# Order of the tensor engine's work in attention and experts, and who evicts the convolution's banks, in a fused transformer block

## The chip, the cores and the metric

The program runs on one core of a Trainium2 chip. Its engines are TensorE (PE, matrix products into the accumulation memory PSUM), VectorE (DVE), ScalarE (ACT), GpSimd (POOL) and the queue of SyncE (SP), which starts the DMA transfers; each follows its own list of instructions, and semaphores order them among each other. The metric is the device time of one execution, in microseconds (us).

## What is computed

A tensor x of 128 batches x 32 channels x 512 goes through four stages. Each adds something to x that is computed from a style-dependent convolution of x:

```python
x = x + attn0(cond(x, style))     # 32 heads of 16, over the heads of one token
x = x + experts(cond(x, style))   # dense + 8 gated low-rank experts
x = x + latent(cond(x, style))    # latent attention, 32 heads, causal over 32 channels
x = x + signs(cond(x, style))     # three dense layers with weights of +1 and -1

def cond(x, style):               # four layers: same, up, same, down
    for i, typ in enumerate(TYPES):
        s = style @ mw[i].T + mb[i]
        weight = SCALE * w[i] * s[:, None, :, None]
        weight = weight * rsqrt(sum(weight**2) + EPS)
        x = conv(x, weight, typ) + b[i]

def attn0(h):
    q, k, v = (h @ w.T + b for w, b in ...)            # reshaped to (B, S, H, D)
    scores = einsum('bshd,bstd->bsht', q, k) / sqrt(D)
    return einsum('bsht,bstd->bshd', softmax(scores), v)
```

## The kernel before

The rows of x are cut into 32 groups of 128 (4 batches x 32 channels). A stage walks over its groups, one per step, so the program has 128 steps t and one to finish. Each step has a main part for group t and a late part for group t-1. The convolution runs ahead of the stage by superblocks of four groups: its work is spread over a round of four steps, k = t % 4 = 0 to 3, so a stage has 8 rounds.

What stands in which place is written out by hand: `PE_ORDER`, `ACT_ORDER`, `DVE_ORDER` and `POOL_ORDER` hold, for each stage, four tuples of names, one for each k. `fill` puts the convolution's names at the places "1", "2" and "3" of a stage's own order. `slots` turns a tuple into calls, and each engine executes them strictly in that order; a call begins with the semaphore waits of its work. A name with a number is a piece of a longer piece of work (`BV.0` to `BV.3`).

Names of the convolution (lines of the profile on PE): `C1` conv1 (L277), `WA` and `EA` (L293, L319), `WB` (L309) and `EB` (L329, L335) prepare the composed taps of the later layers and the edges; `Y.0` to `Y.2` conv2 to conv4 in one, 112 products in pieces of 32, 32 and 48 (L364); `EC` the edges of it (L347); `CT` turns two groups of the result (L378). On ACT and DVE the same names are the evictions: `C1` (L392, L427) and `Y` four banks each, split between ACT and DVE by `ACT_BANKS`, `WA` (L444, writes `wp`), `EA` (L456 and following, writes `x3e`), and `CT` and `CU`, the high and the low half of the turned groups in `yTs` ("taps", L419 on ACT, L508 on DVE). `CU` writes the buffer of a group whose last projection must be done.

Names of attention: `B1` the projections of queries and keys (L961, 24 products of 128x512), `B2` the scores (L989), `BV` the values' projection (L972, 12 products in four pieces), `B3` the products with the values for the group before (L1010, four pieces of 64 fp32 products of 32x18). DVE: `B1q`, `B1k`, `B1v` evict queries (`qz`), keys (`kd`) and values (`v`), `B2` the maximum and `e`, `BE` turns `e` to `eT`, `B1t` turns queries and keys, `B1w` the values, `B3.0` and `B3.1` (L1100, L1102) divide the heads into `ctxh`, and `B3.2` turns them into `ctxt` (L1109). ACT: `B2` the exponentials, `BY` a reordered copy `yTv` of the taps. `B1.0` waits for `ctxh` of the group before, `BV.0` for `e`, `B3.0` for `eT`, `B3.2` for `ctxh` of `B3.0`, `B2.0` for the values' eviction `v`: they share banks of PSUM.

Names of the experts: `B1` the projection to experts and gates (L590, 128x138), its gates on ACT and DVE (L1213 to L1267), `B2` the turn of the weighted `hw` (L1198) and its split `hwT`, `B3` the product with `wb` (L1203), `BB` the base product (L590, 128x512), `WL` one piece of the latent stage's weights a step (PE, ACT, and L1489 on DVE).

Names of the latent stage: a pair of groups takes two steps and four chunks c = 0 to 3; `Q` the queries (L1569, four parts, of which the third waits until ACT has copied the first, `nope_ready`), `V` the products with the latent (L1618), evicted as `oT` in four high parts and four low ones (L1720 on ACT, L1749 and L1753 on DVE), `O` the output product (L1633), `X` the softmax, `NN` the next pair's projections.

The waits that the moved pieces bring along, in short:

```python
    if slot == "C1":                      # PE
        pe.wait_ge(k.yT_low, max(4 * u - 2, 0))
...
    if slot in ("CT", "CU"):              # ACT
        act.wait_ge(k.y_turned, n + 1)
        act.wait_ge(k.b1_done, max(n - 1, 0))
...
        if part == 0:                     # PE, B1 of attention
            if g >= 2:
                pe.wait_ge(k.ctx_ready, 5 * (g - 2) + 4)
...
        if part == 2:                     # PE, Q of latent
            pe.wait_ge(k.nope_ready, 2 * i + 1)
```

Of the kernel before, what the change touches and what calls it, by code (L numbers as in the profile page):

```python
# [16 lines left out]
GB = P // S  # L17
# [38 lines left out]
ATTN, EXPERTS, LATENT, SIGNS = range(4)  # L56
# [20 lines left out]
def batch_of(kind, quad, col):  # L77
# [5 lines left out]
    else:  # L83
# [34 lines left out]
QK_ATTN = (tuple(f"B1.{j}" for j in range(6)) + tuple(f"B2.{j}" for j in range(4))  # L118
           + tuple(f"B1.{j}" for j in range(6, 12)) + tuple(f"B2.{j}" for j in range(4, 8)))
# [3 lines left out]
    return tuple(f"{name}.{j}" for j in range(lo, hi))  # L123


def pv_attn(*middle):

    return ("BV.0", "B3.0", "BV.1", "B3.1") + middle + ("BV.2", "B3.2", "BV.3", "B3.3")


def fill(order, one=(), two=(), end=()):

    places = {"1": one, "2": two, "3": end}
    return tuple(e for entry in order for e in places.get(entry, (entry,)))


EXPERTS_PE = ("1", "B2", "B1", "B3", "2", "WL", "BB")
SIGNS_PE = ("1", "B3", "B1", "B4", "2", "B5", "B2")
EVEN_LATENT = (("1", "NF.0", "NF.1") + parts("Q0", 0, 3) + ("V3", "Q0.3") + parts("O3", 0, 15) + ("S0",)
               + parts("O3", 15, 24) + ("2",) + parts("Q1", 0, 3) + ("V0", "Q1.3") + parts("O0", 0, 15)  # L140
# [19 lines left out]
EVEN_LATENT_ACT = ("1", "NF.0", "NF.1", "Q0.0", "Q0.1", "V3", "X0", "2", "Q1.0", "Q1.1", "V0", "X1")  # L160
ODD_LATENT_ACT = ("1", "Q2.0", "Q2.1", "V1", "CT", "CU", "X2", "Q3.0", "Q3.1", "V2", "NN.0", "NN.1", "X3")
ACT_ORDER = {
    ATTN: (("B2", "C1", "BY", "WE"), ("B2", "WB", "CT", "CU", "BY", "WE"), ("B2", "BY", "Y", "WE"),
           ("B2", "CT", "CU", "BY", "WE")),
    EXPERTS: (("B2", "C1", "B1", "WL"), ("B2", "WB", "B1", "CT", "WL", "CU"), ("B2", "B1", "WL"),
              ("B2", "Y", "B1", "CT", "WL", "CU")),
    LATENT: (fill(EVEN_LATENT_ACT, ("C1",)), fill(ODD_LATENT_ACT, ("WB",)),
             fill(EVEN_LATENT_ACT, (), ("Y",)), fill(ODD_LATENT_ACT)),
    SIGNS: (("C1", "B3", "B4", "B1", "B2"), ("WB", "B3", "B4", "B1", "CT", "CU", "B2"),
            ("B3", "B4", "B1", "B2"), ("Y", "B3", "B4", "B1", "CT", "CU", "B2")),  # L170
}
# [6 lines left out]
DVE_ORDER = {
    ATTN: (fill(ATTN_DVE, end=("WA", "EA")), fill(ATTN_DVE, ("EB",), ("CT", "EC", "CU")),
           fill(ATTN_DVE), fill(ATTN_DVE, (), ("CT", "CU"))),  # L180
    EXPERTS: (("B2", "C1", "B3", "B1", "WA", "EA", "WL"),
              ("B2", "EB", "B3", "B1", "CT", "EC", "WL", "CU"), ("B2", "B3", "B1", "WL"),
              ("B2", "Y", "B3", "B1", "CT", "WL", "CU")),
    LATENT: (fill(EVEN_LATENT_DVE, ("C1",), ("WA", "EA")), fill(ODD_LATENT_DVE, ("EB",), ("EC",)),
             fill(EVEN_LATENT_DVE, (), ("Y",)), fill(ODD_LATENT_DVE)),
    SIGNS: (("C1", "B4", "WA", "EA", "B5", "B2"), ("EB", "B4", "CT", "EC", "CU", "B5", "B2"),
# [1490 lines left out]
def product(l, part, b):  # L1677

    return l.oT[:, part, :, :, b * S:(b + 1) * S].rearrange("p g h s -> p (g h) s")


def latent_scalar(act, nc, k, l, slot, n, part):
# [47 lines left out]
def latent_vector(dve, nc, k, l, slot, n, part):  # L1730
# [310 lines left out]
def scalar_program(act, nc, k):  # L2041
# [32 lines left out]
def vector_program(dve, nc, k):  # L2074
# [231 lines left out]
```

## Time and profile before

| what | value |
|---|---|
| median of 3 runs | 2731.1 us (2728.57 to 2744.11) |
| profiled execution | 2732.32 us |
| its span, first to last instruction | 2730.2 us |
| PE busy | 2482.0 us (91%) |
| PE weight loads busy | 1845.3 us (68%) |
| DVE busy | 1659.9 us (61%) |
| ACT busy | 717.0 us (26%) |
| POOL busy | 169.4 us (6%) |
| mean granted clock of TensorE | 0.957 |

The stages follow each other: after a preparation of some 65 us attention runs to about 862 us, the experts to about 1258 us, the latent attention to about 2370 us, the sign layers to the end. Shares of the whole run mix them, so they are read stage by stage. Busy time of PE counts pipelined products; where it works back to back it is near 100%. The granted clock is a share of full speed, 1.00 or 0.50 at any moment, and a mean between them over a stretch.

### The profile page before, as it was taken

What the parts mean: (1) busy time and instruction counts of PE and PEld (TensorE: products, weight loads), DVE (VectorE), ACT (ScalarE), POOL (GpSimd) and SP (SyncE); (2) the same over time, 40 slices, a digit from 0 to 9 for tenths busy, and PEclk for the clock granted to TensorE, in tenths of its full rate; (3) what the DMA queues carried; (4) which work ended last, traced back from release to release, by engine and by line L of the source; (5) the groups of instructions that cost most, each with busy time, mean ns of one, the idle gap of its engine ahead of it and who ended that gap; (6) DMA issues with size and microseconds to landing.
All of it is one profiled execution on the core that took longest, in us unless ns stands there. A gap on an engine that the chain in (4) does not pass through costs nothing.

```text
span 2730.2 us, 108479 instructions
## 1 busy us (share of the span) xinstructions
PE 2482.0 (91%) x50288; PEld 1845.3 (68%) x50288; DVE 1659.9 (61%) x3391; ACT 717.0 (26%) x1559; POOL 169.4 (6%) x210
## 2 busy tenths in 40 slices
PE   5988988888887999988999999999999999899998
PEld 3666666666655665556777777777777777767676
DVE  5766666666665555555676767676767676633343
ACT  2222122212112222222222222222222222233333
POOL 1000000000001111110000000000000000000000
PEclk8989888998987999999999999999999999999999
DMA  3111111011012344321222222222222222222211
GB/s 128 38 38 39 54 42 38 23 42 42 27 34 85 118 135 135 134 83 63 80 91 82 83 72 79 93 79 94 79 95 76 98 75 97 95 67 79 63 64 55
DMA packets 104867, 204.33 MB, mean 75 GB/s; under 512 B 8289, under 2 KB 11873, under 8 KB 104161
## 3 DMA queue, kind: packets, MB, share of 16 engines
q1 hardware_dynamic: 104416, 197.39, 21.8%
q8 instruction: 396, 6.49, 1.0%
q14 instruction: 55, 0.44, 0.0%
HBM read 159.62 MB, written 37.75 MB: 72 GB/s over the span
## 4 chain that ended last, share of the span: by engine, by line
PE 74%; DVE 18%; issue 6%; ACT 2%; SPq 0%; DMA 0%; DVEq 0%; ACTq 0%
PE ps L590 13%; PE ps L1633 10%; PE ps L364 9%; PE ps L961 8%; PE ps L1569 6%; PE ps L972 4%; PE ps L277 4%; PE ps L1583 4%; PE ps L1010 3%; PE ps L378 2%; PE ps L989 2%; PE ps L309 2%; DVE qf L1740 2%; PE ps L293 1%; DVE scores L1759 1%
## 5 line engine op out<-in xcount | busy, mean ns | idle before, releaser
L1569 PE MATMUL ps<-qaT,wq 128*128 128x256 f32 x2560 | 336.2, 285 | 25.1 <-DVE qf L1740 19.7
L1569 PEld LDWEIGHTS ps<-qaT,wq 128*128 128x128 f32 x2560 | 313.5, 189 | 58.8 <-DVE qf L1740 29.4
L364 PE MATMUL ps<-x,wm 32*32 32x508 f32 x7168 | 273.0, 607 | 27.4 <-DVE yTs L508 13.9
L1633 PE MATMUL ps<-wvo,oT 128*128 128x512 f32 x1024 | 267.9, 402 | 0.9 <-DVE oT L1749 0.9
L961 PE MATMUL ps<-wqkv_parts,yTs 128*128 128x512 f32 x768 | 217.0, 437 | 21.8 <-DVE ctxh L1102 21.0
L1633 PEld LDWEIGHTS ps<-wvo,oT 128*128 128x128 f32 x1024 | 188.0, 189 | 44.4 <-issue 9.5
L364 PEld LDWEIGHTS ps<-x,wm 32*32 32x32 f32 x7168 | 116.0, 104 | 136.7 <-issue 109.5
L961 PEld LDWEIGHTS ps<-wqkv_parts,yTs 128*128 128x128 f32 x768 | 155.3, 209 | 64.6 <-issue 29.7
L1740 DVE TENSOR_TENSOR qf<-ps,rope_turned 128x512 f32<-128x512 f32 x256 | 162.9, 677 | 24.2 <-PE ps L1569 24.2
L1726 ACT ACTIVATE scores<-scores,rms 128x256 f32<-128x256 f32 x128 | 58.1, 501 | 381.9 <-DVE scores L1768 381.7
L972 PE MATMUL ps<-wqkv_parts,yTv 128*128 128x512 f32 x384 | 138.4, 475 | 12.9 <-DVE e L1090 12.9
L1010 PEld LDWEIGHTS ps<-vT,eT 32*32 32x32 f32 x8192 | 85.7, 112 | 94.7 <-issue 88.2
L590 PE MATMUL ps<-w_parts,yTs 128*128 128x138 f32 (+1 forms) x768 | 149.7, 346 | 0.0
L277 PE MATMUL ps<-xin,w1s 32*32 32x512 f32 x3072 | 118.1, 636 | 25.9 <-DVE yTs L508 13.1
L590 PE MATMUL ps<-wsign,hT 128*128 128x512 f32 x512 | 135.7, 407 | 6.1 <-ACT hT L1936 6.1
L590 PEld LDWEIGHTS ps<-w_parts,yTs 128*128 128x128 f32 x768 | 119.7, 197 | 29.5 <-issue 14.7
L1010 PE MATMUL ps<-vT,eT 32*32 32x18 f32 x8192 | 101.0, 194 | 39.1 <-issue 27.0
L1040 ACT ACTIVATE e<-e 128x512 f32<-128x512 f32 x64 | 40.4, 631 | 355.4 <-DVE e L1090 355.4
L1954 DVE TENSOR_TENSOR hT<-ps,hT 128x512 fp32r<-128x512 f32 x64 | 44.3, 692 | 145.8 <-ACT hT L1936 145.7
L508 DVE TENSOR_TENSOR yTs<-ps,yTs 128x512 fp32r<-128x512 f32 x128 | 86.4, 686 | 74.6 <-ACT yTs L419 74.6
L1759 DVE STREAM_TRANSPOSE scores<-ps 128x256 f32<-128x256 f32 x128 | 49.9, 429 | 134.0 <-PE ps L1583 134.0
L419 ACT CAST yTs<-ps 128x512 fp32r<-128x512 f32 x128 | 71.7, 588 | 222.3 <-PE ps L378 134.5
(228 smaller groups left out, 3915.3 us busy)
## 6 DMA issues: line engine op xcount, KB each, us to landing
wvo_low<-wvo_low SPq DMA_DIRECT2D x64, 1024.0 KB, 5.6
x_after<-xres SPq DMA_DIRECT2D x96, 256.0 KB, 2.9
xin<-x_after SPq DMA_DIRECT2D x24, 1024.0 KB, 5.9
xres<-x_after SPq DMA_DIRECT2D x96, 256.0 KB, 2.6
xin<-x SPq DMA_DIRECT2D x8, 1024.0 KB, 5.5
xres<-x SPq DMA_DIRECT2D x32, 256.0 KB, 2.7
latent_stage<-w_o SPq DMA_DIRECT2D x8, 1024.0 KB, 5.4
out<-xres SPq DMA_DIRECT2D x32, 256.0 KB, 2.0
```

The lines of the kernel that those rows point to most:

```text
L277: mm = nc.tensor.matmul(k.pc[q * S:(q + 1) * S, b, :], k.w1s[rows, g, tap * S:(tap + 1) * S], k.xin[rows, g, tap:tap + D], start=tap == 0, ...
L364: mm = nc.tensor.matmul(k.pc[b * S:(b + 1) * S, g, EDGE:D - EDGE], k.wm[rows, b, near, :], k.x2[rows, b, at:at + IN], start=near == 0, sto ...
L508: nc.vector.tensor_tensor(k.yTs[:, 1, g, :, :].rearrange("p c t -> p (c t)"), k.pc[:, 2 + g, :], k.yTs[:, 0, g, :, :].rearrange("p c t -> ...
L590: mm = nc.tensor.matmul(out, xT[:, xpart, c, :], w[:, wpart, c, :], start=start and m + c == 0, stop=last and m == len(parts) - 1 and c == ...
L961: mm = nc.tensor.matmul(k.pb[:, 2 + j, :], k.yTs[:, xpart, n % 2, c, :], a.w[:, j, wpart, c, :], start=at == 0, stop=at == 3 * KC - 1)
L972: mm = nc.tensor.matmul(k.pb[:, 0, :], a.yTv[:, xpart, n % 2, i % KC, :], a.w[:, 2, wpart, i % KC, :], start=i == 0, stop=i == 3 * KC - 1)
L1010: mm = nc.tensor.matmul(k.pb[q * S:(q + 1) * S, 2 + b, m * D // 2 + i * HV:m * D // 2 + (i + 1) * HV], a.eT[rows, q * C8 + i, :], a.vT[row ...
L1569: mm = nc.tensor.matmul(k.pb[:, 2 + kind, j * T2:(j + 1) * T2], lhsT, rhs, start=m == 0, stop=m == len(factors) - 1)
L1583: mm = nc.tensor.matmul(k.pb[b * S:(b + 1) * S, 2 + r, g * P:(g + 1) * P], l.kT[rows, s, tokens], l.qf[rows, s, :, tokens], start=s == 0, ...
L1633: mm = nc.tensor.matmul(k.pb[:, g, :], l.oT[:, int(kind == 1), g, hp, :], l.wvl[:, hp, :] if kind == 2 else l.wvo[:, 4 * c + hp, :], start ...
L1740: v.tensor_tensor(l.qf[:, 1 + j, 2 * part:2 * part + 2, :].rearrange("p h (m s) -> p (h m) s", s=S), k.pb[:, 3, :].rearrange("p (m s) -> p ...
L1759: v.transpose(l.sc[:, r, :, :, :].rearrange("p g h s -> p (g h) s"), k.pb[:, 2 + r, 0:T2].rearrange("p (n s) -> p n s", s=S)).then_inc(k.s ...
```

## The change

In attention the last pieces of `BV` go behind the last pieces of `B3` (`PV_EVEN` for k=0 and 2, `PV_ODD` for k=1, `PV_TURN` for k=3), `EC` goes to the end of k=1, and `Y.2` goes from the end of k=2 to ahead of `BV.0` in k=3. On DVE `B3.2` goes ahead of `B1v`, and `CU` behind the step's own work; on ACT `Y` goes to k=3 and `BY` ahead of `CU`. In the experts `C1` (k=0) and `Y.0` (k=2) go behind `B1`, and `WL` ahead of the taps on all three engines. In latent attention `ACT_BANKS` becomes 4 and ACT casts three of four parts of `oT`. Nothing is computed otherwise; the number of instructions stays the same.

```diff
-def pv_attn(*middle):
-
-    return ("BV.0", "B3.0", "BV.1", "B3.1") + middle + ("BV.2", "B3.2", "BV.3", "B3.3")
+PV_EVEN = ("BV.0", "B3.0", "BV.1", "B3.1", "BV.2", "B3.2", "B3.3", "BV.3", "3")
+PV_ODD = ("BV.0", "B3.0", "BV.1", "B3.1", "2", "B3.2", "B3.3", "BV.2", "BV.3", "3")
+PV_TURN = ("BV.0", "B3.0", "BV.1", "B3.1", "BV.2", "2", "B3.2", "B3.3", "BV.3", "3")
...
-EXPERTS_PE = ("1", "B2", "B1", "B3", "2", "WL", "BB")
+EXPERTS_PE = ("1", "B2", "B1", "3", "B3", "WL", "2", "BB")
...
-    ATTN: (QK_ATTN + ("C1",) + pv_attn() + ("WA", "EA"),
-           QK_ATTN + ("WB", "EB") + pv_attn("CT", "EC"),
-           QK_ATTN + ("Y.0",) + pv_attn() + ("Y.1", "Y.2"),
-           QK_ATTN + pv_attn("CT")),
+    ATTN: (QK_ATTN + ("C1",) + fill(PV_EVEN, end=("WA", "EA")),
+           QK_ATTN + ("WB", "EB") + fill(PV_ODD, (), ("CT",), ("EC",)),
+           QK_ATTN + ("Y.0",) + fill(PV_EVEN, end=("Y.1",)),
+           QK_ATTN + ("Y.2",) + fill(PV_TURN, (), ("CT",))),
...
-ACT_BANKS = {ATTN: 4, EXPERTS: 2, LATENT: 2, SIGNS: 2}
+ACT_BANKS = {ATTN: 4, EXPERTS: 2, LATENT: 4, SIGNS: 2}
...
-        for b in range(2):
+        for b in range(GB - 1):
...
-        for b in range(2, GB):
+        for b in range(GB - 1, GB):
```

The orders of ACT and DVE are changed by the same kind of edit. PE in attention, the steps k=2 (from the scores on) and k=3, before:

```order
L989 MATMUL ps<-kT,qT 32x32 x64
L364 MATMUL ps<-x,wm 32x508 x32
...
L364 MATMUL ps<-x,wm 32x508 x80
L961 MATMUL ps<-wqkv_parts,yTs 128x512 x12
L989 MATMUL ps<-kT,qT 32x32 x64
L961 MATMUL ps<-wqkv_parts,yTs 128x512 x12
L989 MATMUL ps<-kT,qT 32x32 x64
L972 MATMUL ps<-wqkv_parts,yTv 128x512 x3
```

and of the changed kernel, whose lines have numbers higher by three:

```order
L992 MATMUL ps<-kT,qT 32x32 x64
L367 MATMUL ps<-x,wm 32x508 x32
...
L1013 MATMUL ps<-vT,eT 32x18 x64
L975 MATMUL ps<-wqkv_parts,yTv 128x512 x3
L367 MATMUL ps<-x,wm 32x508 x32
L964 MATMUL ps<-wqkv_parts,yTs 128x512 x12
L992 MATMUL ps<-kT,qT 32x32 x64
L964 MATMUL ps<-wqkv_parts,yTs 128x512 x12
L992 MATMUL ps<-kT,qT 32x32 x64
L367 MATMUL ps<-x,wm 32x508 x48
L975 MATMUL ps<-wqkv_parts,yTv 128x512 x3
```

The 80 products of `Y.1` and `Y.2` between the two steps are now 32, and the other 48 stand ahead of `BV.0`; `B3.2` and `B3.3` are one row of 64.

DVE in attention, the end of step k=1 from `B1t.1` on, before:

```order
L1074 STREAM_TRANSPOSE kT<-kd 128x32x32
L508 TENSOR_TENSOR yTs<-ps,yTs 128x512
L488 TENSOR_TENSOR yends<-ps,table 128x16
...
L508 TENSOR_TENSOR yTs<-ps,yTs 128x512
L1100 RECIPROCAL rs<-ps 128x16
L1102 TENSOR_TENSOR ctxh<-ps,rs 128x256
L1078 TENSOR_TENSOR v<-ps,bqkv 128x512
L1082 STREAM_TRANSPOSE vT<-v 128x16x32
L1109 STREAM_TRANSPOSE ctxt<-ctxh 128x16x2x16
```

and of the changed kernel:

```order
L1077 STREAM_TRANSPOSE kT<-kd 128x32x32
L511 TENSOR_TENSOR yTs<-ps,yTs 128x512
L1103 RECIPROCAL rs<-ps 128x16
L1105 TENSOR_TENSOR ctxh<-ps,rs 128x256
L1112 STREAM_TRANSPOSE ctxt<-ctxh 128x16x2x16
L1081 TENSOR_TENSOR v<-ps,bqkv 128x512
L1085 STREAM_TRANSPOSE vT<-v 128x16x32
L511 TENSOR_TENSOR yTs<-ps,yTs 128x512
L491 TENSOR_TENSOR yends<-ps,table 128x16
```

`CU` (the second `yTs`) and the edges have moved behind the step's own evictions.

PE in the experts, step k=0, before:

```order
L590 MATMUL ps<-w_parts,yTs 128x512 x12
L277 MATMUL ps<-xin,w1s 32x512 x48
L1198 MATMUL ps<-ident,hw 128x128
L590 MATMUL ps<-w_parts,yTs 128x138 x12
L1203 MATMUL ps<-wb_parts,hwT 128x512 x3
L293 MATMUL ps<-wv,ct 64x2x96 x32
L319 MATMUL ps<-x2e,cw 64x16 x24
L1423 MATMUL ps<-latent_stage 64x64 x16
```

and of the changed kernel:

```order
L593 MATMUL ps<-w_parts,yTs 128x512 x12
L1201 MATMUL ps<-ident,hw 128x128
L593 MATMUL ps<-w_parts,yTs 128x138 x12
L280 MATMUL ps<-xin,w1s 32x512 x48
L1206 MATMUL ps<-wb_parts,hwT 128x512 x3
L1426 MATMUL ps<-latent_stage 64x64 x16
L296 MATMUL ps<-wv,ct 64x2x96 x32
L322 MATMUL ps<-x2e,cw 64x16 x24
```

Conv1 (`xin`) has gone behind `B2` and `B1`, and `WL` (`latent_stage`) ahead of `WA` and `EA`.

## Rows read from the trace of the kernel before

**Rows 1.** Windows by stage (attention, experts): length, busy us of each engine, clock, DMA
```profile
core 0: us, PE busy (x) PEld busy (x) DVE busy (x) ACT busy (x) POOL busy (x), PEclk, DMA share, GB/s
65.30:862.00 796.70, 698.69 (x22060) 488.43 (x22058) 500.14 (x718) 167.28 (x434) 61.40 (x65) 0.89 0.12 39
862.00:1258.00 396.00, 354.87 (x5628) 235.43 (x5616) 219.44 (x705) 105.83 (x273) 64.65 (x69) 0.98 0.36 118
```

**Rows 2.** Waits of PE in attention, 65 to 862 us: total us, times, longest
```profile
PE ps L1010 <- issue: 27.0, 26, 2.8
PE ps L961 <- DVE ctxh L1102: 21.0, 15, 1.5
PE ps L972 <- DVE e L1090: 12.9, 8, 1.6
PE ps L1010 <- DVE eT L1095: 11.1, 14, 1.1
```

**Rows 3.** Windows right after three waits of attention; the clock is third from last
```profile
138.70:145.50 6.80, 6.07 (x142) 4.86 (x142) 4.36 (x5) 0.59 (x1) 0.00 (x0) 0.50 0.02 5
831.60:838.40 6.80, 5.73 (x142) 4.61 (x142) 5.10 (x5) 0.59 (x1) 0.00 (x0) 0.50 0.02 5
445.90:452.70 6.80, 6.11 (x82) 4.53 (x84) 4.48 (x8) 1.42 (x5) 1.73 (x1) 0.50 0.11 41
```

**Rows 4.** Timeline of PE in attention: start, duration, what, [idle before <- releaser]
```profile
443.46 0.96 PE L972 MATMUL ps<-wqkv_parts,yTv 128*128 128x512 f32 x3
444.35 0.73 PE L1010 MATMUL ps<-vT,eT 32*32 32x18 f32 x64
446.59 5.46 PE L961 MATMUL ps<-wqkv_parts,yTs 128*128 128x512 f32 x12 [1.51 <-DVE ctxh L1102]
...
453.33 3.05 PE L961 MATMUL ps<-wqkv_parts,yTs 128*128 128x512 f32 x12
...
633.43 1.45 PE L972 MATMUL ps<-wqkv_parts,yTv 128*128 128x512 f32 x3 [1.61 <-DVE e L1090]
```

**Rows 5.** Timeline of DVE at the end of an odd step of attention
```profile
593.97 0.69 DVE L508 TENSOR_TENSOR yTs<-ps,yTs 128x512 fp32r<-128x512 f32 x1 [1.67 <-ACT yTs L419]
...
594.86 0.42 DVE L1102 TENSOR_TENSOR ctxh<-ps,rs 128x256 f32<-128x256 f32 x1
```

**Rows 6.** Timeline of PE in the experts, `Y.2`
```profile
1089.46 3.39 PE L364 MATMUL ps<-x,wm 32*32 32x508 f32 x96
```

**Rows 7.** Timeline of ACT in attention, four banks of conv4
```profile
623.47 2.77 ACT L392 ACTIVATE wp_y<-ps,table 128x508 f32<-128x508 f32 x4 [14.32 <-PE ps L364]
```

**Rows 8.** Timeline of PE in attention, k=0, inside `B3`
```profile
566.91 0.32 PE L1010 MATMUL ps<-vT,eT 32*32 32x18 f32 x10 [2.59 <-issue]
```

**Rows 9.** Waits of PE in the experts, 862 to 1258 us
```profile
PE ps L364 <- DVE yTs L508: 13.9, 8, 3.1
PE ps L277 <- DVE yTs L508: 13.1, 8, 2.3
PE ps L309 <- DVE x3e L456: 6.4, 7, 1.8
```

**Rows 10.** Timeline of PE in the experts, k=0
```profile
1054.33 3.40 PE L277 MATMUL ps<-xin,w1s 32*32 32x512 f32 x96 [1.55 <-DVE yTs L508]
...
1057.74 1.54 PE L590 MATMUL ps<-w_parts,yTs 128*128 128x138 f32 x12
```

**Rows 11.** Timeline of DVE in the experts, k=0: conv1's banks, and `WL`
```profile
1058.53 1.52 DVE L427 TENSOR_SCALAR x<-ps,table 128x512 f32<-128x512 f32 x2
...
1068.37 0.68 DVE L1489 TENSOR_TENSOR wvo_low_stage<-ps,wvo 128x512 fp32r<-128x512 f32 x1
```

**Rows 12.** Timeline of ACT in latent attention, k=0
```profile
1534.17 1.45 ACT L392 ACTIVATE x<-ps,table 128x512 f32<-128x512 f32 x2 [2.79 <-PE ps L277]
1535.55 0.59 ACT L1714 COPY qf<-ps 128x512 f32<-128x512 f32 x1
...
1538.59 0.65 ACT L1720 CAST oT<-ps 128x256 fp32r<-128x256 f32 x2
```

**Rows 13.** Timeline of PE in latent attention, k=0, three parts of `Q`
```profile
1534.06 3.80 PE L1569 MATMUL ps<-qaT,wq 128*128 128x256 f32 x30
```

More of the change, by code:

```diff
@@ L146 @@
 PE_ORDER = {
-    ATTN: (QK_ATTN + ("C1",) + pv_attn() + ("WA", "EA"),
-           QK_ATTN + ("WB", "EB") + pv_attn("CT", "EC"),
-           QK_ATTN + ("Y.0",) + pv_attn() + ("Y.1", "Y.2"),
-           QK_ATTN + pv_attn("CT")),
-    EXPERTS: (fill(EXPERTS_PE, ("C1",), ("WA", "EA")), fill(EXPERTS_PE, ("WB", "EB"), ("CT", "EC")),
-              fill(EXPERTS_PE, ("Y.0",), ("Y.1",)), fill(EXPERTS_PE, ("Y.2",), ("CT",))),
+    ATTN: (QK_ATTN + ("C1",) + fill(PV_EVEN, end=("WA", "EA")),
+           QK_ATTN + ("WB", "EB") + fill(PV_ODD, (), ("CT",), ("EC",)),
+           QK_ATTN + ("Y.0",) + fill(PV_EVEN, end=("Y.1",)),
+           QK_ATTN + ("Y.2",) + fill(PV_TURN, (), ("CT",))),
+    EXPERTS: (fill(EXPERTS_PE, (), ("WA", "EA"), ("C1",)),
+              fill(EXPERTS_PE, ("WB", "EB"), ("CT", "EC")),
+              fill(EXPERTS_PE, (), ("Y.1",), ("Y.0",)), fill(EXPERTS_PE, ("Y.2",), ("CT",))),
     LATENT: (fill(EVEN_LATENT, ("C1",), ("WA", "EA")),
@@ L162 @@
 ACT_ORDER = {
[L163 to L166, printed above, removed]
+    ATTN: (("B2", "C1", "BY", "WE"), ("B2", "WB", "CT", "BY", "CU", "WE"), ("B2", "BY", "WE"),
+           ("B2", "Y", "CT", "BY", "CU", "WE")),
+    EXPERTS: (("B2", "C1", "B1", "WL"), ("B2", "WB", "B1", "WL", "CT", "CU"), ("B2", "B1", "WL"),
+              ("B2", "Y", "B1", "WL", "CT", "CU")),
     LATENT: (fill(EVEN_LATENT_ACT, ("C1",)), fill(ODD_LATENT_ACT, ("WB",)),
@@ L172 @@
 ATTN_DVE = ("B1q", "B2.0", "B1k", "B2.1", "BE", "B1t.0", "1", "B3.0", "B1t.1", "2", "B3.1",
-            "B1v", "B1w", "B3.2", "3", "WE")
+            "B3.2", "B1v", "B1w", "3", "WE")
 EVEN_LATENT_DVE = ("1", "NF.0", "NF.1", "Q0.0", "V3", "Q0.1", "X0.0", "O3", "WT.1", "X0.1", "2", "Q1.0",
@@ L178 @@
 DVE_ORDER = {
[L179 to L183, printed above, removed]
+    ATTN: (fill(ATTN_DVE, end=("WA", "EA")), fill(ATTN_DVE, ("EB",), ("CT",), ("CU", "EC")),
+           fill(ATTN_DVE), fill(ATTN_DVE, (), ("CT",), ("CU",))),
+    EXPERTS: (("B2", "C1", "B3", "B1", "WL", "WA", "EA"),
+              ("B2", "EB", "B3", "B1", "WL", "CT", "EC", "CU"), ("B2", "B3", "B1", "WL"),
+              ("B2", "Y", "B3", "B1", "WL", "CT", "CU")),
     LATENT: (fill(EVEN_LATENT_DVE, ("C1",), ("WA", "EA")), fill(ODD_LATENT_DVE, ("EB",), ("EC",)),
```

## The prediction

> **What bounds the kernel now.** I read the stages first: one row of the windows for each. TensorE (PE) is busy 699 of 797 us in attention and 355 of 396 us in the experts, DVE far less [rows 1]. PE sets the pace, and in attention it also runs slow: its mean granted clock there is 0.89. Second come PE's waits in that stretch [rows 2]. Four rows carry it: 21.0 us in 15 waits for `ctxh` ahead of `B1.0`, 12.9 us in 8 for `e` ahead of `BV.0`, 11.1 us in 14 for `eT` ahead of `B3.0`, and 27.0 us in 26 inside `B3` that no engine ends ("issue"). Third is the granted clock in narrow windows [rows 3]: it reads 0.50, the lower of its two levels (1.2 GHz), for 6.8 or 3.4 us from such a wait on. Fourth is PE's timeline around them [rows 4]: 1.51 us stand at the end of an odd step, 1.61 us behind the projections of step k=3, the only one of a round without convolution work at that place. The reader is to see that these places are few and fixed.
>
> **Attention, waits.** (a) In k=1 and k=3 `B3.3` now stands ahead of the last pieces of `BV` (two and one, 0.96 us each [rows 4]), and in k=1 `EC` follows too. `B1.0` waits for DVE's `ctxh` of `B3.3`. Before, DVE came there late, because the tap eviction `CU` stood ahead of it and had itself waited 1.67 us [rows 5]. Now `CU` is behind. Left are the reciprocal, `ctxh` (0.42 us) and the handing over, together an estimated 0.9 us from the end of `B3.3`, against 0.96 us of cover in k=3 and over 1.9 us in k=1. So the 21.0 us go, with nothing to spare in k=3. (b) In k=3 the longest part of conv4, `Y.2`, moves from the end of k=2 to just ahead of `BV.0`. The same 48 products (96 passes) take 3.39 us in the experts [rows 6]. That covers the 1.61 us for `e` and what follows for `eT`: 12.9 us and an estimated 9 of the 11.1 us. Together 21.0 + 12.9 + 9 = **-43 us**. Bounds: -25 (k=3's `ctxh` wait stays and some of `eT`) and -45 (all three rows).
>
> What is late next? `B1v`, DVE's eviction of the values, waits for a `BV.3` that now nearly ends the step, and stands behind the transposition `ctxt`. It must be done before `B2.0`, which comes 3.05 us after the next `B1.0` [rows 4]; by DVE's order it is done about half-way. `CU`, and in k=1 `EC`, end about when the queries are ready for DVE. ACT evicts conv4 behind `Y.2` in 2.77 us [rows 7]; ahead of `CT`, which needs it, PE has three pieces of `BV` (2.9 us) and two of `B3`. I cost these at nothing, upwards at +5.
>
> **Attention, clock.** The low time of the stage is 2 x (1 - 0.89) x 796.7 = 175 us. A stretch of 0.50 follows all 8 waits for `e` (51 us together; the first and the last in [rows 3]) and 11 of the 15 for `ctxh` (54 us; one in [rows 3]). The same 12 projections of `B1` took 5.46 us beginning there and 3.05 us at full clock [rows 4], 2.41 us lost in a stretch of 6.8, or 0.35 per us. (51 + 54) x 0.35 = 37 us. Shorter stops remain near these places, so I take four fifths: **-30 us**. Bounds: 0, if the clock falls for the stops that remain, and -55, if most of the other 70 us of low time go too.
>
> **Attention, instruction supply.** The longest "issue" wait, 2.59 us, stands in `B3` of k=0 [rows 8], when the load of `xin` that conv1 has just freed begins. Now `B3.2` and `B3.3` stand next to each other in every step, 0.73 us each [rows 4], and PE no longer stops for the waits in which the supply could catch up. The nearest row is the 27.0 us [rows 2]; I let it grow by a third: **+8 us**. Bounds: -5 and +40.
> By the Trainium skill ("Runtime: NRT & Kernel Launch", "Instruction fetch mechanics") an engine fetches its next block of instructions while it executes the present one, and crossing a block is mostly hidden. By that rule this term would be 0 and the time 8 us lower; the 27.0 us of [rows 2] speak against it.
>
> **Experts.** PE waits 13.9 us in 8 for a tap (`yTs`) ahead of `Y.0` in k=2 and 13.1 us in 8 ahead of conv1 in k=0 [rows 9]; both are `CU`, which can start only when `BB` of the step before is done. Now the turn `B2` and the projection `B1` (1.54 us [rows 10]) come first, need no `CU` and cover it. In k=2 nothing is late behind: the gates of k=2 have all of `Y.0` to `Y.2` to be ready in. **-13 us**, bounds -10 and -14. In k=0 DVE is the chain: conv1's two banks, `xres`, the gates, then `wp` and `x3e`, for which PE waits 6.4 us in 7 ahead of `WB` [rows 9]. Conv1 began behind a wait of 1.55 us and took 3.40 us, so it ended 4.95 us into the step [rows 10]; now `B2` and `B1` stand ahead in place of the wait, and it ends at about 5.0. DVE began its banks 0.80 us after that end, since `hwT` was ahead [rows 10, 11], and now can begin after 0.15: 0.65 us sooner. Then `WL` (0.68 us [rows 11]) stands ahead of `wp`: 0.65 - 0.68, nothing. The wait of 1.55 us goes and comes back ahead of `WB`. **0 us**, bounds -12 (all of it kept) and +6 (`WL` unhidden in 8 rounds).
>
> **Latent attention.** ACT now evicts all four banks of conv1 and of conv4, and casts three parts of `oT` instead of two. Two banks took 1.45 us [rows 12], four took 2.77 us in attention [rows 7]. They stand ahead of ACT's copy of the first query piece (0.59 us), which began at 1535.55 [rows 12], and which PE's third piece needs. PE's three pieces begin at 1534.06 and take 3.80 us [rows 13], so the third begins at 1536.6; the copy would now run from 1534.17 + 2.77 = 1536.9 to 1537.5. That is a new wait of 0.95 us in k=0 and, by the same rows, behind conv4 in k=2: 16 x 0.95 = **+15 us**. Bounds 0 (if something late behind it takes it up) and +17. Nothing should: DVE's chain hangs on PE's scores, and the 1.5 us taken from DVE lie where it idles. The third cast: two took 0.65 us [rows 12], three take an estimated 1.0, and `O.0` comes about 1.2 us behind the products. **0 us**, bounds -8 (DVE is late and has one cast less) and +20.
>
> **Sum.** -43 - 30 + 8 - 13 + 0 + 15 + 0 = -63 us. The profiled execution took 2732.3 us (span 2730.2 and 2.1 around it), 1.2 us over the median of 2731.1: 2732.3 - 63 = 2669 for such an execution, **2668 us** as a median.
>
> **The rivals.** *The supply takes the place.* The waits go, but PE stops for instructions instead and the clock falls for those stops. For it: 26 such stops now, and the dense pair. Against it: most passages of `B3` have none. With half of the 43 and none of the 30: 2731 - 22 + 8 - 13 + 15 = 2719.
> *Slower than before, by the same resource in one place.* If the joined `B3.2` and `B3.3` ran out in each of the 32 steps for the 2.59 us of [rows 8], that is +83 us without the clock's 30: 2731 - 43 - 13 + 15 + 83 = 2773. It turns slower from about 1.3 us a step (43 + 13 - 15 = 41 us over 32). Against it: so long a stop now stands once in four steps.
> *The clock comes wholly free*, -55 for -30, and the supply doesn't grow: 2635.
> *ACT becomes the bound in latent.* If the third cast delays `O.0` by one cast (0.33 us) in each of 128 chunks, +42 us: 2710. For it: the slack is only 0.2 us. Against it: casts wait for nothing else.
> *No effect*, because the order does not change where PE waits: against it, the rows of the orders.
>
> **How the numbers follow.** Forecast (2650 to 2695) 0.62; supply takes the place (2695 to 2725) 0.15, of which 0.06 is above 2717; ACT in latent 0.07; clock free (2625 to 2650) 0.09; slower by supply 0.05; no effect 0.02. The range leaves out the slower rival, no effect, the upper end of the supply and the lowest of the free clock, 0.17: 2634 to 2712. A measurement of this kernel tells about 0.5% (13.7 us) from no change. Faster than 2717: 0.62 + 0.09 + 0.07 + 0.09 = 0.87; within: 0.06 + 0.02 = 0.08; slower: 0.05.
>
> **What would show it.** In attention the waits for `ctxh` ahead of `B1.0` and for `e` ahead of `BV.0` are gone, the mean clock rises from 0.89 to about 0.94, the stage is 65 us shorter. In the experts the `yTs` waits are gone and the one for `x3e` ahead of `WB` has grown from 0.9 to about 2.4 us. In latent 16 waits of 1 us for ACT's `qf` are new. I would be wrong if the "issue" rows of `B3` grow past 60 us, if the clock stays at 0.89, or if PE waits for `oT` in every chunk.

## The result, and the profile after

The changed kernel takes **2693.6 us** (median of 4 runs, 2687.2 to 2697.0) beside 2734.8 us (median of 4, 2728.6 to 2744.1) for the kernel before in the same comparison: a ratio of 0.9844, 95% interval 0.9807 to 0.9881, so 1.2 to 1.9% faster, some 43 us. The forecast was 2668 us, a gain of 63. The profiled execution took 2695.1 us, its span is 2693.0 us (2730.2 before), its mean granted clock 0.968 (0.957 before).

The windows by stage of the changed kernel; the third row is the latent attention (columns as in [rows 1]):

```profile
core 0: us, PE busy (x) PEld busy (x) DVE busy (x) ACT busy (x) POOL busy (x), PEclk, DMA share, GB/s
63.00:817.50 754.50, 676.69 (x22068) 465.45 (x22066) 496.62 (x723) 170.31 (x437) 60.73 (x65) 0.92 0.13 41
817.50:1223.80 406.30, 373.33 (x5820) 252.20 (x5820) 223.62 (x728) 108.81 (x284) 64.87 (x69) 0.96 0.35 115
1223.80:2334.50 1110.70, 1037.79 (x16819) 843.46 (x16820) 716.01 (x1517) 338.01 (x704) 19.24 (x31) 1.00 0.26 84
```

A stage is best measured between the same two instructions of both kernels. From the first eviction of the queries to the last `ctxt`, attention took 799.4 us before and takes 754.6 now, **-45** where -65 was forecast. From the first `hw` to the first `oT`, the experts took 405.8 and take 396.2, -10 for -13. From the first to the last `oT`, the latent attention took 1093.6 and takes 1110.7, +17 for +15. These are -38 of the span's -37. The 20 us that are missing against the forecast are missing in attention. One profile tells the length of attention to some us only: four kernels with the old orders there (before, runs 2 to 4) have 794.2 to 799.4 us, mean 796.8, and three with the new ones (changed, runs 1 and 10) 754.6 to 756.3, mean 755.4, so by groups it is -41.

The waits of PE in attention, changed kernel, 63 to 817.5 us (total us, times, longest; to be read beside [rows 2]):

```profile
PE ps L1013 <- issue: 42.6, 35, 4.1
PE ps L992 <- issue: 7.1, 7, 2.2
PE ps L367 <- issue: 6.1, 9, 1.3
PE ps L280 <- issue: 4.1, 4, 1.3
PE ps L992 <- DVE e L1093: 4.1, 2, 2.6
PE ps L312 <- issue: 3.9, 5, 1.2
PE ps L1013 <- DVE eT L1098: 3.0, 6, 0.5
```

The 21.0 us for `ctxh` ahead of the projections and the 12.9 for `e` ahead of `BV.0` are gone, the 11.1 for `eT` are 3.0. Adding up all waits of PE over 0.06 us in the stage, those for data went from 50.4 to 9.3 us (-41). But those that no engine ends went from 47.5 to 68.1 (+21), and in `B3` from 27.0 in 26 [rows 2] to 42.6 in 35. Where they stand shows in PE's timeline of the changed kernel, an even step:

```profile
441.48 0.65 PE L1013 MATMUL ps<-vT,eT 32*32 32x18 f32 x55
443.01 0.26 PE L1013 MATMUL ps<-vT,eT 32*32 32x18 f32 x9 [0.89 <-issue]
443.20 0.96 PE L975 MATMUL ps<-wqkv_parts,yTv 128*128 128x512 f32 x3
444.11 1.18 PE L1013 MATMUL ps<-vT,eT 32*32 32x18 f32 x116
446.76 0.33 PE L1013 MATMUL ps<-vT,eT 32*32 32x18 f32 x12 [1.47 <-issue]
447.02 1.65 PE L975 MATMUL ps<-wqkv_parts,yTv 128*128 128x512 f32 x3
```

The joined `B3.2` and `B3.3` are 128 products in a row (by the profile's count, which takes each of these fp32 products twice; the program's order has 64), and PE stops for 1.47 us after 116 of them. In k=0, 1 and 2 that pair stops in 23 of 24 steps, 28.1 us together, and in k=3 in two of eight (3.0 us). Before, the same two pieces stopped for 16.3 us in the whole stage. (All three numbers leave out the one stop after the last step.)

The clock went the same way. The windows of the changed kernel at two such stops:

```profile
445.10:451.90 6.80, 5.33 (x147) 4.06 (x135) 4.29 (x6) 0.00 (x0) 2.35 (x3) 0.50 0.11 40
629.40:639.60 10.20, 9.24 (x254) 7.06 (x254) 6.64 (x9) 0.00 (x0) 3.28 (x3) 0.50 0.08 29
```

The time at the lower of the two levels (0.50, 1.2 GHz) fell from 191 to 126 us, counting each stretch that begins in the stage to its end (the last one reaches 10 us beyond the stage in both kernels). Before, some 90 us of it followed the waits for `e` and `ctxh` [rows 3], and most of the rest a stop inside `B3`. Now 20 of its 23 stretches begin during a stop inside `B3` or up to 6 us after its begin. So the clock's old reason was removed, and the other one gave about a third of that time back.

In the experts and in the latent attention (PE's waits, 817.5 to 1223.8 and 1223.8 to 2334.5 us):

```profile
PE ps L312 <- DVE x3e L459: 12.1, 7, 2.5
...
PE ps L280 <- DVE yTs L511: 1.4, 1, 1.4
...
PE ps L1572 <- DVE qf L1743: 19.7, 32, 1.2
PE ps L1621 <- DVE probsT L1782: 13.6, 24, 0.6
PE ps L1572 <- ACT qf L1717: 12.2, 15, 0.9
```

The 27.0 us for taps [rows 9] are down to about 5, the wait for `x3e` has grown from 6.4 to 12.1 (0.9 to 1.7 us each), and the wait for ACT's `qf` is new: 12.2 us in 15. ACT and then PE, latent attention, behind conv4:

```profile
1430.09 2.77 ACT L395 ACTIVATE wp_y<-ps,table 128x508 f32<-128x508 f32 x4 [5.90 <-PE ps L367]
1432.74 0.59 ACT L1717 COPY qf<-ps 128x512 f32<-128x512 f32 x1
...
1430.79 1.81 PE L1572 MATMUL ps<-qaT,wq 128*128 128x256 f32 x14
1433.39 1.44 PE L1572 MATMUL ps<-qaT,wq 128*128 128x256 f32 x10 [0.79 <-ACT qf L1717]
```

Four banks take ACT 2.77 us here, the copy of the first query piece stands behind them, and PE's next piece begins when that copy ends: the mechanism of the forecast. From 1430.79 the 24 products take 4.04 us; at the 3.80 us for 30 of [rows 13] they would take 3.04, so this wait costs 1.0 us, 0.79 of it idle.

### The profile page after: what moved, and what is told of

It is laid out like the page before. It is cut to its first block, busy times and chain, and to the rows that moved or that the text cites. A ratio compares the mean times of both kernels' runs of the same rounds, so it can differ in the third digit from the quotient of the medians.

```text
span 2693.0 us, 108463 instructions
## 1 busy us (share of the span) xinstructions
PE 2467.0 (92%) x50288; PEld 1826.4 (68%) x50288; DVE 1603.5 (60%) x3295; ACT 754.6 (28%) x1655; POOL 169.0 (6%) x210
## 4 chain that ended last, share of the span: by engine, by line
PE 75%; DVE 14%; issue 7%; ACT 3%; SPq 0%; DMA 0%; DVEq 0%; ACTq 0%
PE ps L593 13%; PE ps L1636 10%; PE ps L367 10%; PE ps L964 7%; PE ps L1572 5%; PE ps L975 4%; PE ps L280 4%; PE ps L1586 4%; PE ps L1013 3%; PE ps L992 3%; PE ps L312 2%; PE ps L381 2%; PE ps L296 1%; PE ps L1621 1%; DVE scores L1762 1%
## 5 line engine op out<-in xcount | busy, mean ns | idle before, releaser
L367 PE MATMUL ps<-x,wm 32*32 32x508 f32 x7168 | 282.8, 624 | 13.7 <-issue 11.6
L964 PE MATMUL ps<-wqkv_parts,yTs 128*128 128x512 f32 x768 | 201.0, 412 | 0.9 <-ACT yTs L422 0.3
L964 PEld LDWEIGHTS ps<-wqkv_parts,yTs 128*128 128x128 f32 x768 | 144.3, 195 | 44.9 <-issue 13.5
L1013 PE MATMUL ps<-vT,eT 32*32 32x18 f32 x8192 | 94.6, 188 | 46.6 <-issue 42.6
L975 PE MATMUL ps<-wqkv_parts,yTv 128*128 128x512 f32 x384 | 131.2, 458 | 1.7 <-issue 1.7
L1636 PE MATMUL ps<-wvo_low,oT 128*128 128x512 f32 x512 | 128.5, 393 | 0.0
L593 PEld LDWEIGHTS ps<-wsign,hT 128*128 128x128 f32 x512 | 91.1, 188 | 48.6 <-issue 22.5
```

Source lines behind the costliest of these rows:

```text
L367: mm = nc.tensor.matmul(k.pc[b * S:(b + 1) * S, g, EDGE:D - EDGE], k.wm[rows, b, near, :], k.x2[rows, b, at:at + IN], start=near == 0, sto ...
L593: mm = nc.tensor.matmul(out, xT[:, xpart, c, :], w[:, wpart, c, :], start=start and m + c == 0, stop=last and m == len(parts) - 1 and c == ...
L964: mm = nc.tensor.matmul(k.pb[:, 2 + j, :], k.yTs[:, xpart, n % 2, c, :], a.w[:, j, wpart, c, :], start=at == 0, stop=at == 3 * KC - 1)
L975: mm = nc.tensor.matmul(k.pb[:, 0, :], a.yTv[:, xpart, n % 2, i % KC, :], a.w[:, 2, wpart, i % KC, :], start=i == 0, stop=i == 3 * KC - 1)
L1013: mm = nc.tensor.matmul(k.pb[q * S:(q + 1) * S, 2 + b, m * D // 2 + i * HV:m * D // 2 + (i + 1) * HV], a.eT[rows, q * C8 + i, :], a.vT[row ...
L1636: mm = nc.tensor.matmul(k.pb[:, g, :], l.oT[:, int(kind == 1), g, hp, :], l.wvl[:, hp, :] if kind == 2 else l.wvo[:, 4 * c + hp, :], start ...
```

## The experiments

**The theory** by now: attention's gain is the waits less what comes back as stops for instructions and as clock that falls for these stops; joining `B3.2` and `B3.3` is part of that price; `ACT_BANKS` costs the latent attention 16 us; the third cast nothing. **The rivals**: the stops of `B3` come from the load of `xin` alone; the latent attention's loss is the cast; one edit alone (`Y.2`) brings the gain. Numbers of a single profile have to be read with care here: the same orders in attention differed by up to 10 us from profile to profile (735.5 and 745.1 below), so the stage is compared over groups of kernels.

**1. Latent attention as before, the rest of the change kept**

```diff
-ACT_BANKS = {ATTN: 4, EXPERTS: 2, LATENT: 4, SIGNS: 2}
+ACT_BANKS = {ATTN: 4, EXPERTS: 2, LATENT: 2, SIGNS: 2}
...
-        for b in range(GB - 1):
+        for b in range(2):
...
-        for b in range(GB - 1, GB):
+        for b in range(2, GB):
```

> The changed kernel with the latent stage as before (two banks and two casts on ACT). Theory: the 15 new waits of PE for ACT's qf (12.2 us) are this part's whole price, and the stage grew by 17 us; it gives 2694 - 17 = 2677 us, the stage from 1111 back to 1094 us, and nothing moves in attention. Rival (the stage grew because the stages before left it in another phase, not for ACT): 2690 to 2697 us.

Measured: 2680.4 us, ratio 0.9805 [0.9777, 0.9834]. The stage is back at 1092.9 us (1110.7 in the changed kernel), and the row for ACT's `qf` is gone from its waits:

```profile
PE ps L1572 <- DVE qf L1743: 19.5, 32, 1.1
```

By the times alone the intervals of this kernel and of the changed one overlap; the next two settle it.

**2. The banks alone, and 3. the casts alone, each on the kernel before**

```diff
-ACT_BANKS = {ATTN: 4, EXPERTS: 2, LATENT: 2, SIGNS: 2}
+ACT_BANKS = {ATTN: 4, EXPERTS: 2, LATENT: 4, SIGNS: 2}
```

> The kernel before with ACT evicting all four banks of conv1 and conv4 in the latent stage (ACT_BANKS 4 there), casts as before. Theory: this alone makes the 16 waits for qf of about 0.95 us; the stage grows by 15 to 17 us and the kernel takes about 2750 us. Rival (the third cast is what costs): 2730 to 2738 us.

```diff
-        for b in range(2):
+        for b in range(GB - 1):
...
-        for b in range(2, GB):
+        for b in range(GB - 1, GB):
```

> The kernel before with three of four casts of oT on ACT and one on DVE, banks as before. Theory: O.0 is covered by the last part of Q, so PE waits nowhere new: 2730 to 2738 us. Rival (ACT's third cast delays O.0 in each of 128 chunks by up to 0.33 us): up to 2775 us.

Measured: the banks 2745.4 us, 1.0059 [1.0038, 1.0081], 16 us slower, with the stage at 1110.6 us; the casts 2727.6 us, 1.0005 [0.9989, 1.0020], with the stage at 1093.1. The banks alone give the whole loss and its row; the third cast is hidden. PE's waits in the latent attention with the banks alone:

```profile
PE ps L1569 <- ACT qf L1714: 13.0, 16, 1.0
```

The stage grew by 17 us and this row by 12 to 13. Most of the rest is in the query products themselves: their rows (2490 products in each kernel) take 329.6 us together in the changed kernel and 325.1 before, with two banks 325.5 in run 3 and 324.9 in run 8, with four 329.9 in run 2 and 329.7 in run 10. A row that is broken up by the wait is longer by about 0.3 us than one in a single run.

**4. The experts' orders alone on the kernel before**

```diff
-EXPERTS_PE = ("1", "B2", "B1", "B3", "2", "WL", "BB")
+EXPERTS_PE = ("1", "B2", "B1", "3", "B3", "WL", "2", "BB")
```

with `C1` and `Y.0` in the new place 3, and the orders of DVE and ACT as in the change.

> The kernel before with the experts' orders of the change alone. Theory: the 27 us of waits for yTs go; in k=0 they come back as a wait for x3e ahead of WB. By the prediction's terms 2734 - 13 = 2721 us; by the profile of the changed kernel, in which the wait for x3e grew by 6 us only but 3 us of stops came, 2734 - 10 = 2724 us, and the wait for x3e is 12 us in 7. If k=0's wait were not turned into another, it would be 2708 us.

Measured: 2720.0 us, 0.9968 [0.9955, 0.9982], a gain of 5 to 12 us. In its profile the stage went from 405.8 to 391.6 us, -14.2, and the sum of all waits of PE in it from 46.0 to 31.6, -14.4: the term of the sum was of the right size there. By place, the waits ahead of `Y.0` in k=2 fell from 13.9 to 1.4 us; in k=0 those ahead of conv1 fell from 13.1 to 2.3, and the wait for `x3e` rose from 6.4 to 13.1. In the changed kernel the same orders brought -9.6. Its time at the lower clock in this stage was 24 us, and 14 in run 4 and before; with the same orders in the experts the stage took 391 to 393 us in the profiles with 14 us at that clock (runs 1, 4, 8 and 10) and 396 to 397 in those with 24 (changed, runs 7 and 11). So the 4 us between are scatter of the clock, and no other term.

**5. `Y.2` alone on the kernel before, and 6. everything but `Y.2`**

```diff
-           QK_ATTN + ("Y.0",) + pv_attn() + ("Y.1", "Y.2"),
-           QK_ATTN + pv_attn("CT")),
+           QK_ATTN + ("Y.0",) + pv_attn() + ("Y.1",),
+           QK_ATTN + ("Y.2",) + pv_attn("CT")),
```

(ACT's `Y` goes to k=3 with it)

> The kernel before with Y.2 of attention moved to k=3 ahead of BV.0 (and ACT's eviction with it), nothing else. Theory: the waits for e (12.9 us) and most of those for eT (11.1 us) go, the 51 us at the lower clock behind them go too (18 us), stops without a releaser hardly grow: about 2735 - 21 - 15 = 2699 us. Rival (the clock falls anyway, and stops take the place of waits): 2715 to 2735 us.

```diff
-           QK_ATTN + ("Y.0",) + fill(PV_EVEN, end=("Y.1",)),
-           QK_ATTN + ("Y.2",) + fill(PV_TURN, (), ("CT",))),
+           QK_ATTN + ("Y.0",) + fill(PV_EVEN, end=("Y.1", "Y.2")),
+           QK_ATTN + fill(PV_TURN, (), ("CT",))),
```

> The changed kernel with Y.2 of attention back at the end of k=2 (and ACT's eviction there). Theory: the waits for e (13 us) and for eT (8 us) return, the stretches at the lower clock behind them too, and stops without a releaser fall; Y.2 alone was worth about 25 us, so ratio to the kernel before 0.993 to 0.996, and the waits for ctxh stay away. Rival (the moved BV alone brings nothing, all of attention's gain was Y.2): attention at 795 us or more, ratio 1.000 or above, the latent price included.

Measured: `Y.2` alone 2709.0 us, 0.9907 [0.9880, 0.9935]; the change without it 2716.8 us, 0.9940 [0.9920, 0.9959]. Two readings of the same parts agree: `Y.2` is worth 0.93% on the kernel before and 0.9940 - 0.9844 = 0.96% on the changed one, 25 to 26 us; the order of `BV` and `B3` is what remains of 0.9940 without the experts (-0.32%) and with the latent attention (+0.59%), -0.87% or 24 us. The profiles say 26 and 20 us for the two in attention, against the mean of 796.8. So neither edit brings the gain alone. PE's waits in attention with `Y.2` alone:

```profile
PE ps L1010 <- issue: 30.8, 29, 3.9
PE ps L961 <- DVE ctxh L1102: 19.8, 15, 1.5
PE ps L364 <- issue: 11.5, 12, 1.5
...
PE ps L1010 <- DVE eT L1095: 2.9, 6, 0.6
```

and with all but `Y.2`:

```profile
PE ps L1013 <- issue: 37.9, 35, 3.1
PE ps L975 <- DVE e L1093: 12.9, 8, 1.6
PE ps L1013 <- DVE eT L1098: 9.9, 14, 1.1
```

Each edit removes just its own rows. And each brings stops: with `Y.2` alone, where nothing is joined, the waits for data fell by 23 us (50.4 to 27.5) and the stops that no engine ends grew by 13 (47.5 to 60.4), where the forecast had said "hardly" (and 2699 us for the measured 2709), spread over `B3`, conv4 (L364: 7.2 to 11.5) and others; without `Y.2` they are 59.0. More than half of what a removed wait gave came back as such stops, wherever it was removed.

**7. `B3.2` and `B3.3` taken apart again**, a piece of `BV` between them, in k=1 and k=3 `B3.3` still ahead of the last piece of `BV` (in k=0 and k=2 `B3.3` comes last again; in k=3 `CT` moves ahead of `B3.2` too):

```diff
-PV_EVEN = ("BV.0", "B3.0", "BV.1", "B3.1", "BV.2", "B3.2", "B3.3", "BV.3", "3")
-PV_ODD = ("BV.0", "B3.0", "BV.1", "B3.1", "2", "B3.2", "B3.3", "BV.2", "BV.3", "3")
-PV_TURN = ("BV.0", "B3.0", "BV.1", "B3.1", "BV.2", "2", "B3.2", "B3.3", "BV.3", "3")
+PV_EVEN = ("BV.0", "B3.0", "BV.1", "B3.1", "BV.2", "B3.2", "BV.3", "B3.3", "3")
+PV_ODD = ("BV.0", "B3.0", "BV.1", "B3.1", "2", "B3.2", "BV.2", "B3.3", "BV.3", "3")
+PV_TURN = ("BV.0", "B3.0", "BV.1", "B3.1", "2", "B3.2", "BV.2", "B3.3", "BV.3", "3")
```

> The changed kernel with a piece of BV between B3.2 and B3.3 in every step of attention, BV.3 still last in k=1 and 3. Theory (the joined pair drains the supply of instructions): the stops inside the third run of B3, 31 us in attention now, fall to about 12 us, the clock gains too, and the kernel takes about 2672 us; the waits for ctxh stay away. Rival (the supply is limited over the whole round, a stop that goes here comes there): all stops without a releaser stay near 68 us and the time within 4 us of 2694 us.

Measured: 2687.3 us, 0.9830 [0.9800, 0.9859]. **8. The same with the edit of run 1**

> The changed kernel with both repairs: a piece of BV between B3.2 and B3.3 everywhere, and the latent stage as before. If the two parts are independent: attention 742 us and latent 1093 us as in the runs with one repair each, 2694 - 13 (attention) - 17 (latent) = about 2665 us. If the latent part only shifted time: 2680 us.

Measured: 2669.4 us, 0.9777 [0.9753, 0.9801] (run 1 alone: 0.9805 [0.9777, 0.9834]). The times say -4 and -8 us for taking the pair apart, with intervals that overlap both times: alone they don't show it. The profiles do, by group. Three kernels with the pair joined (changed, run 1, run 10) and four with it apart (runs 7, 8, 9, 11):

| attention stage | joined | apart |
|---|---|---|
| length, us | 754.6, 756.3, 755.2 | 742.2, 735.5, 745.1, 739.0 |
| stops no engine ends, us | 68, 73, 63 | 63, 59, 66, 58 |
| at clock 0.50, us | 126, 120, 133 | 92, 85, 89, 89 |

Apart is 15 us shorter by these means, and no length of one group reaches into the other. The stops fell by 7 us only, and there the groups overlap (63 and 66); the time at the lower clock fell by 38, which at the 0.35 per us of the prediction is an estimated 13, 5 us more than is left for it. The row of `B3` in run 7:

```profile
PE ps L1013 <- issue: 31.8, 33, 3.8
```

against 42.6 in the changed kernel. The forecast for run 7 had the direction only: it said 22 us less, and the medians say 6, the ratios 4, the stage of its profile 12; most of the stops that had come with the change don't go with the joining. By the times the effect is about half of what the profiles show, since the profiled executions of runs 7 to 9 lay 1 to 17 us below their own medians.

**9. `WL` behind the taps of conv1 on DVE in the experts' k=0**, on top of run 8:

```diff
-    EXPERTS: (("B2", "C1", "B3", "B1", "WL", "WA", "EA"),
+    EXPERTS: (("B2", "C1", "B3", "B1", "WA", "EA", "WL"),
```

> The kernel with both repairs, and in k=0 of the experts DVE's WL behind WA and EA again, as before the change. Theory (DVE's chain of gates, WL, wp, x3e ends the wait ahead of WB): the wait for x3e falls from 12.4 us in 7 to about 8 us, the kernel by 3 to 5 us. Rival (ACT's copy of the gates starts late and is the chain): no change of that wait.

It rests on DVE's timeline of the changed kernel, k=0 of the experts:

```profile
1014.92 0.29 DVE L1270 TENSOR_TENSOR hw<-ag,wts 128x128 f32<-128x128 f32 x1
1015.13 0.68 DVE L1492 TENSOR_TENSOR wvo_low_stage<-ps,wvo 128x512 fp32r<-128x512 f32 x1
1015.73 1.55 DVE L447 TENSOR_TENSOR wp_y<-ps,table 128x640 f32<-128x640 f32 x2
1017.19 0.21 DVE L459 TENSOR_TENSOR x3e<-ps,table 128x64 f32<-128x64 f32 x1
```

PE waits 1.78 us for that `x3e`, and `WL` stands ahead of its chain with 0.68 us. Measured: **2658.2 us, 0.9729 [0.9710, 0.9748]**, below run 8 with intervals that don't overlap, and the fastest of all. The row of `x3e` in the experts:

```profile
PE ps L312 <- DVE x3e L459: 8.0, 6, 1.8
```

That is 4.4 us less than run 8's 12.4; the time at the lower clock in the stage fell from 13.7 to 3.4 us, and the stage from 391.4 to 382.5. The forecast named the row rightly; the 3 to 5 us that it gave the kernel left the clock out, and the medians differ by 11.

**10. The load of `xin` held back** in the changed kernel until the step's later work (`WA`) is done, and **11. the same on top of run 8**:

```diff
+    if 2 <= u < 10:
+        sp.wait_ge(k.wa_done, u)
```

> The changed kernel with the 1 MB load of xin in attention held back until WA has run, at the end of k=0, so that it does not meet B3. Theory (the transfer delays the page of instructions): the stops of k=0 inside B3 (19 us in 8 rounds) fall under 5 us, and with the clock the kernel takes about 2672 us. Rival (conv1's own instructions drain the supply): the stops of k=0 stay, 2690 to 2697 us. If the transfer only meets another dense place, the stops move to the start of k=1.

> The kernel with both repairs, and the load of xin in attention held back until WA has run. Theory (the total supply over a round sets the stops, the load only their place): within 5 us of the kernel with both repairs, stops without a releaser as many. Rival (with the dense pair gone the load is the last cause): the 15 us of stops in k=0 inside B3 go and the kernel is 10 to 20 us faster.

Measured: run 10 2694.3 us, 0.9849 [0.9816, 0.9882], no change where 2672 us were forecast; run 11 2666.2 us, 0.9757 [0.9738, 0.9777], 0.2% below run 8 with intervals that overlap. But the lengths of the stops changed. One place of k=0, first in the changed kernel, with the load of `xin` beginning at 622.62:

```profile
624.99 0.68 PE L1013 MATMUL ps<-vT,eT 32*32 32x18 f32 x58
629.80 0.30 PE L1013 MATMUL ps<-vT,eT 32*32 32x18 f32 x6 [4.12 <-issue]
...
631.61 1.38 PE L1013 MATMUL ps<-vT,eT 32*32 32x18 f32 x119
633.54 0.31 PE L1013 MATMUL ps<-vT,eT 32*32 32x18 f32 x9 [0.56 <-issue]
```

and in run 10, the load beginning at 639.60:

```profile
629.32 0.68 PE L1015 MATMUL ps<-vT,eT 32*32 32x18 f32 x58
630.75 0.24 PE L1015 MATMUL ps<-vT,eT 32*32 32x18 f32 x6 [0.75 <-issue]
...
631.83 1.18 PE L1015 MATMUL ps<-vT,eT 32*32 32x18 f32 x119
634.77 0.31 PE L1015 MATMUL ps<-vT,eT 32*32 32x18 f32 x9 [1.77 <-issue]
```

PE stops after the 58th and after the 119th product in both. Both places stay fixed in the stream of instructions, whatever the load does; the length of each stop changes. Between them lie 6 + 3 + 119 = 128 products, with a weight load each 256 instructions. The DMA queues of the changed kernel from 620.1 to 627.2 us, the first part of that stop among it:

```profile
q1 hardware_dynamic: 501, 1.01, 44.7%
q8 instruction: 1, 0.02, 1.0%
```

Queue q8 brings PE its instructions, in blocks of 16 KB (the "page" in the text of run 10). One such block (begun at 620.19) came in those 7 us, beside 1.01 MB of data, nearly all of it `xin`; the next began at 627.27, and PE went on at 629.80. In run 10 the blocks began at 620.53, 624.18, 628.42 and 632.37, one each 3.6 to 4.2 us. So that stop is a late block, held up by the load. Without the load it is shorter and not gone, and the one behind it is longer.

The same holds for the whole stage. One joined pair of the changed kernel that nothing stops:

```profile
467.45 1.45 PE L1013 MATMUL ps<-vT,eT 32*32 32x18 f32 x128
```

Over attention of the changed kernel (62.96 to 817.54 us) q8 brought 173 blocks, and PE did 22068 products and 22066 weight loads: about 256 instructions a block. All 69 stops of over 0.06 us that no engine ends finished 2.1 to 3.2 us after the last block had begun to load, and so did all 53 of the kernel before; of the waits for data only 5 of 14 and 12 of 41 did. So these stops are waits for a block, as far as their times can tell. In none of the kernels did a block begin less than 3.2 us after the one before (3.35 in the changed kernel; the mean was 4.6 us before and is 4.35 now), and the joined pair uses up 256 instructions in 1.45 us. How many blocks lie ready ahead of PE, and what sets the 3.2 us, is not shown.

Over the stage, run 10's waits:

```profile
PE ps L1015 <- issue: 26.4, 28, 2.3
PE ps L994 <- issue: 10.4, 6, 3.0
PE ps L369 <- issue: 8.6, 10, 1.4
PE ps L314 <- issue: 6.2, 5, 1.7
```

`B3` has 26.4 us for 42.6, the scores (L994) 10.4 for 7.1, conv4 8.6 for 6.1, `WB` (L314) 6.2 for 3.9, and all together 63.3 for 68.1. Run 11 shows the same against run 8: `B3` 29.9 to 16.3, the others up, the sum 58.5 to 57.8. The rival, that the load alone makes these stops, falls: it sets how long each of them is, and hardly how much they take together.

## Why the prediction was right and where it was wrong

The time lay in the range, and each term had its sign. The forecast gain of 63 us was 20 us too large, by one step and what hangs on it. The median, 2693.6, is 1.4 us from the band of the rival "supply takes the place", less than the four runs differ among themselves: that it fell on this side of 2695 is luck, and what happened lies between the two.

**What failed: the term for the instruction supply, +8, and with it the clock, -30.** The prediction took one third of the 27.0 us of `B3` [rows 2]. Measured are +21 us, by two errors. First, the base: the stops that no engine ends were 47.5 us over the whole stage, and they grew in the scores, the convolutions and `WB` too. Secondly the size: a wait that goes was also time in which instructions were loaded. With `Y.2` alone, which joins nothing, 13 of 23 us came back (run 5); the joining itself adds 7 by the groups of runs 7 to 9 and 11. The prediction named that mechanism ("PE no longer stops for the waits in which the supply could catch up") and gave it a third of one row, where half of the removed waits, some 20 us, would have been right. The clock followed: an estimated -23 us (65 us less of low time, by 0.35) and not -30, since 20 of 23 stretches of 0.50 now go with a stop in `B3`. This was the lower bound's reason ("if the clock falls for the stops that remain"), and it decided a quarter of the term. It was so in part before: of the eleven stretches that the prediction put down to `ctxh`, two (13.65 us each, from 387.88 and 783.82 us on) had begun ahead of their wait, behind stops in `B3`, so they were not `ctxh`'s to give back. Together -41 + 21 - 23 = -43, against the stage's -45 in this profile and -41 by groups.

By the Trainium skill ("Runtime: NRT & Kernel Launch", "Instruction fetch mechanics") the crossing from one block of instructions to the next is mostly hidden. The trace doesn't agree for this stage: 68 us of 755 are such stops, each at the coming of a block (run 10).

**Attention, waits, -43:** -41. (a) went as worked out: no wait for `ctxh` ahead of `B1.0` is left, in k=3 either, where 0.96 us of cover stood against 0.9. (b) `e` went fully, `eT` by 8.1 where 9 were estimated.

**Experts, -13:** -14 where the orders stand alone (run 4), -10 in the changed kernel. In k=0 the wait of 1.55 us was to come back whole ahead of `WB`. It came back by about half: `x3e` grew from 0.9 to 1.7 us each and not to 2.4. That `WL` now counts there was the term 0.65 - 0.68; run 9 shows that it could be had for nothing.

**Latent attention, +15:** +17 in the profile, +16 by run 2. The wait came in 15 places at 0.8 us, 12.2 us, and 4.5 us more went into the broken-up rows of query products (run 2), so a place cost 1.1 us where 0.95 was forecast. The third cast at 0 is shown by run 3, and the rival "ACT becomes the bound" falls.

**The other rivals.** "Supply takes the place" (2719) was right in its mechanism and too strong. The slower one (2773) asked for 2.59 us in each of 32 steps; the joined pair has 31.1 us over 32 steps where 16.3 were before, 0.5 more each, which is short of the 1.3 from which it would have decided. "I would be wrong if `B3` grows past 60" didn't happen; it grew to 42.6, and that test looked at one line where the sum of all such rows should have stood.

## What to carry to other kernels

Where the profile shows stops that no engine ends, add them up over the whole stage before taking waits away there, and expect a good part of each removed wait to return as such stops, and the clock to fall for them as it fell for the waits. Keep dense runs of short instructions apart by long ones: count the instructions, and ask whether 256 of them take less time than the closest two blocks of instructions in the trace (here 1.45 us against 3.2). And an eviction moved to the idlest engine can still stand ahead of the one small copy that the busiest engine waits for: look at what is queued behind it, not at the engine's share.

## What the runs showed of the hardware

- Stops that no engine ends stand at fixed places of the instruction stream (after products 58 and 119, 256 instructions apart, in both kernels, with the load of `xin` under them in one and behind them in the other); the load changed their length, 4.12 to 0.75 us and 0.56 to 1.77 us.
- PE's instructions come in blocks of 16 KB, one for about 256 products and weight loads (173 for 44134 in attention). All 69 such stops of the changed kernel's attention ended 2.1 to 3.2 us after a block had begun to load, and all 53 before. In attention of all 13 traces none began less than 3.2 us after the one before; what sets that is open.
- The total of such stops changed little when a load was moved (68.1 to 63.3 us, 58.5 to 57.8).
- Two stops of 0.89 and 1.47 us inside `B3` began at 442.12 and 445.29 us, and 6.8 us at 0.50 began at 445.12, just ahead of the second: as long a stretch as behind a single wait of 1.5 us [rows 3].
